# Constant products in TensorE's waits, and an earlier place for two bias products, in a graph network with attention and experts

### What does this kernel compute?

```python
x = x + _L0_gnn_ref(_layernorm(x), edge_index, L0_gnn_W, L0_gnn_b)      # relu(sum over edges of normalised x @ W + b)
x = x + _L0_ffn_ref(_layernorm(x)[None], ...)[0]                        # attention over 64 learnt slices, 8 heads
x = x + _L1_gnn_ref(_layernorm(x), edge_index, ...)                     # two hypergraph convolutions with prelu
x = x + _L1_ffn_ref(_layernorm(x)[None], ...)[0]                        # 8 experts, the two best per node
```

### What does the change do?

A function `idle_products(bank, count)` is added. It issues `count` products of `ident16` with `zero16`, 128 by 512 columns each, into a PSUM bank that holds nothing that is still to be read. It is called at eight places, with 147 products in all. The two bias products of the attention (L1402) are moved from behind its last transposes to ahead of the wait of those transposes. Nothing else changes on any engine.

```diff
+        def idle_products(bank, count):
+            for _ in range(count):
+                nc.tensor.matmul(ps[bank][:, :], ident16[:], zero16, start=True, stop=True)
...
             turn(0)
+            idle_products(4, 14)
             for n in range(NC):
                 pe.wait_ge(z_cp.sem, z_cp.at(n + 1))
...
+            idle_products(2, 7)
             pe.wait_ge(s_cd.sem, s_cd.at(2))
             for t in range(NPAIR):
                 last = nc.tensor.transpose(ps[2 + t // 2][...], tok[:, t, :], ident[:])
...
+            for b in range(2):
+                nc.tensor.matmul(ps[2 + b][:, :], eighth[:], bias[0:1, 1, :].unsqueeze(1).to_broadcast([1, 2, F]),
+                                 start=True, stop=False)
+            idle_products(4, 4)
             pe.wait_ge(s_cd.sem, s_cd.at(6))
             for t in range(NPAIR):
                 last = nc.tensor.transpose(ps[4 + t // 2][...], att[:, t, :], ident[:])
             last.then_inc(s_mm.sem, 1)
 
-            for b in range(2):
-                nc.tensor.matmul(ps[2 + b][:, :], eighth[:], bias[0:1, 1, :].unsqueeze(1).to_broadcast([1, 2, F]),
-                                 start=True, stop=False)
+            idle_products(6, 5)
             pe.wait_ge(s_cd.sem, s_cd.at(7))
...
                     pe.wait_ge(w_all.sem, 1)
                     for b in range(NSB):
                         for s in range(QB):
+                            if b == 0 and s == 0:
+                                idle_products(0, 6)
                             if b * QB + s + AHEAD < QUADS:
                                 quad_pe(pe, b * QB + s + AHEAD)
...
                     gate_logits(pe, q + 2)
+                    idle_products(7, 18)
                     for q in range(BATCHES - 3, BATCHES):
                         gate_turn(pe, q)
...
                 nc.tensor.matmul(ps[1][:, 0:NC * X], ones[:], pick.rearrange("p c e -> p (c e)"), ...)
+                idle_products(6, 75)
                 pe.wait_ge(e_dv.sem, 4)
                 for t in range(2 * NC):
                     last = nc.tensor.matmul(ps[5][:, 0:3 * HALVES], oh_lane[:, t, :], ...)
...
+                idle_products(6, 18)
                 turn(0)
                 for n in range(TILES):
```

### What did one profiled run look like?

How to read it: one execution, slowest core, us unless ns; L and a number is a source line. 1 busy time by engine, 2 the same in 40 slices (tenths; PEclk the granted TensorE clock), 3 DMA queues, 4 the chain that set the end, 5 groups by cost and what they waited for, 6 DMA issues and landing times. The chain is left out here.

```text
span 1345.5 us, 19575 instructions
## 1 busy us (share of the span) xinstructions
PE 1219.1 (91%) x7295; PEld 837.6 (62%) x7295; DVE 569.8 (42%) x1529; ACT 474.0 (35%) x1142; POOL 198.6 (15%) x201
## 2 busy tenths in 40 slices
PE   2399999979989999999999999999999627999995
PEld 1277777735547644457777544467777526888884
DVE  5878777567753512223333333222222461222221
ACT  5765666357743597740000010001222301222221
POOL 3000000023310000000000000000000005767673
PEclk8599999989999999999999999999999758999998
DMA  5231133400003054465655444576653154666662
GB/s 174 40 123 68 59 121 123 145 20 0 1 0 124 19 176 149 147 150 132 135 123 131 139 147 147 154 187 162 153 120 70 46 196 129 145 146 148 147 161 45
DMA packets 253596, 154.90 MB, mean 115 GB/s; under 512 B 172536, under 2 KB 242375, under 8 KB 253364
## 3 DMA queue, kind: packets, MB, share of 16 engines
q1 hardware_dynamic: 242420, 138.56, 37.0%
q0 software_dynamic: 11072, 14.97, 6.0%
HBM read 78.48 MB, written 35.00 MB: 84 GB/s over the span
## 5 line engine op out<-in xcount | busy, mean ns | idle before, releaser
L969 PE MATMUL bank<-weights,agg_in_out 128*128 128x320 f16 x2000 | 274.8, 299 | 0.0
L983 PE MATMUL bank<-weights 128*128 128x512 f16 x1250 | 270.9, 379 | 1.0 <-issue 0.9
L969 PEld LDWEIGHTS bank<-weights,agg_in_out 128*128 128x128 f16 x2000 | 195.7, 98 | 76.2
L983 PEld LDWEIGHTS bank<-weights 128*128 128x128 f16 x1250 | 121.8, 98 | 149.5 <-DVEq L1775 2.1
L1106 PE MATMUL bank<-weights,agg_in_out 128*128 128x320 f16 x1000 | 164.1, 300 | 0.0
L799 POOL TENSOR_TENSOR shift<-shift,rstd 128x5 f32<-128x5 f32 x15 | 3.7, 245 | 921.5 <-ACT rstd L804 921.5
L514 ACT CAST weights<-bank 128x500 f16<-128x500 f32 x160 | 114.4, 723 | 69.9 <-PE bank L503 69.9
L1106 PEld LDWEIGHTS bank<-weights,agg_in_out 128*128 128x128 f16 x1000 | 92.0, 98 | 26.6
L2229 PE MATMUL bank<-wk,weights 128*128 128x256 f32 (+1 forms) x512 | 104.9, 359 | 1.2 <-DVE wk L2275 0.9
L2244 PE MATMUL bank<-weights 128*128 x448 | 105.4, 384 | 0.4 <-ACT weights L2260 0.2
L2260 ACT ACTIVATE weights<-bank,weights 128x256 f32<-128x256 f32 (+1 forms) x128 | 50.3, 444 | 156.0 <-PE bank L2229 142.8
(11 more groups left out here) (353 smaller groups left out, 1420.4 us busy)
## 6 DMA issues: line engine op xcount, KB each, us to landing
weights<-counts_source_target SPq DMA_DIRECT2D x50, 800.0 KB, 4.6
counts_source_target<-weights SPq DMA_DIRECT2D x5, 4000.0 KB, 13.9
weights<-in_L_ffn_W SPq DMA_DIRECT2D x32, 512.0 KB
weights<-in_L_ffn_W SPq DMA_DIRECT2D x4, 1024.0 KB, 5.5
rows_and_gates<-normed SPq DMA_DIRECT2D x1, 3300.0 KB, 12.0
out<-residual SPq DMA_DIRECT2D x1, 3072.0 KB
residual<-in_x SPq DMA_DIRECT2D x4, 640.0 KB, 7.9
weights<-in_L_ffn_b SPq DMA_DIRECT2D x1, 1024.0 KB, 7.7
```

What stands on the lines that cost most here:

```text
L969: last = nc.tensor.matmul(bank, source[:, 5 * k + c, part * F + fh * P:part * F + fh * P + P], MB[:, k, c, h * HALF:(h + 1) * HALF], start ...
L983: last = nc.tensor.matmul(ps[j][:, :], MB[:, k, c, j * P:(j + 1) * P], source[:, 5 * k + c, :], start=(k == 0 and c == 0), stop=(k == 4 an ...
```

### How fast was the old version?

| what | value |
|---|---|
| median of 3 runs | 1347.27 us (1346.84 to 1347.62) |
| profiled execution, its own time | 1347.26 us |
| span of the profiled execution, first to last instruction | 1345.5 us |
| PE busy, share of the span | 1219.1 us, 91% |
| DVE / ACT / POOL busy | 42% / 35% / 15% |
| mean granted clock of PE | 0.949 |

### What happened to the run time?

Change in run time: -0.98%.

The changed kernel takes 1334.34 us (median; 1334.23 to 1335.45), the kernel before in the same session 1347.44 (1346.84 to 1348.27). The ratio is 0.9902, with a 95% interval of 0.9891 to 0.9914: 13.1 us less. The forecast was 1334.7.

The account below looks back on a forecast made before the run. TensorE, busy 91% of the span, was taken to bound the kernel, its work behind waits slowed by a low clock. Seven terms summed to 12.6 us: 1347.3 - 12.6 = 1334.7, range 1330.5 to 1341.

Parts of the forecast that it names:

- 1 quad 16: Quad 16: six products ahead bring its half-clock work to full clock; 1.0 us taken, bounds 0 and 1.4.
- 2 slices: Slices: fourteen products ahead speed the first logits, though 3.5 us stays empty; 1.0 us taken, bounds 0 and 1.9.
- 3 attention, first half: Attention's first half: seven products ahead let q, k and v take 2.8 us; 1.5 taken, bounds 0 and 1.6.
- 4 attention, second half: Attention's second half: earlier bias and constant products keep the last products at full clock; 3.7 us taken, full gain 4.1.
- 5 gate: Gate: eighteen products ahead speed the logits and last records; 2.0 us taken, bounds -2 (products cold) and 2.3.
- 6 routing: End of routing: seventy-five products ahead keep the 50 products at full clock; 2.3 us taken, bounds 0 and 2.3.
- 7 experts: Experts' first tile: eighteen products ahead speed transposes and first hidden products; 1.1 us taken, bounds -0.3 and 2.2.
- the waits hide them: All places: the added products fit in TensorE's waits if the clock is mostly up, so they cost nothing there.
- third rival: Products with zeros don't move the clock, so cold ones outlast routing, gate and experts waits: +14.6, 1361.9 us; chance 0.06.
- The full gain: First rival: the products hold the clock at all seven places, giving all 15.8 us: 1331.5; chance 0.10.
- second rival: The clock falls in the waits all the same; slices, experts and gate give nothing: 6.4 us, 1340.9; chance 0.20.
- A path that lies elsewhere: The clock is held, but VectorE and ScalarE are the path; only the earlier bias's 3.2 us counts: 1344.1; chance 0.04.

Follow-up runs that it names:

- second profile: The changed kernel run once more, unchanged, on the same chip as three later runs: 1334.7 us, ratio 0.9905.
- ramps: The changed kernel with its 147 constant products on a ramp of 0 to 127 times the same ramp, instead of identity times zeros: 1334.37 us.
- one-row run: The changed kernel with the same 147 products using one row of the identity and one row of zeros: 1360.45 us, ratio 1.0101.
- The run with 30 products: The changed kernel with 30 products instead of 14 at the slices, 36 new mid-routing, 32 instead of 18 at the experts: 1332.91 us.
- the earlier bias alone: The changed kernel without any of the 147 constant products, the two bias products staying at their earlier place: 1344.44 us, ratio 0.9979.
- the filled kernel: The changed kernel with 30 products instead of 14 at slices, 36 new mid-routing, 89 instead of 75 at routing's end, 29 instead of 18 at experts: 1331.52 us.

### Why was the prediction right, step by step?

The forecast of 12.6 us stands against 13.1 of the medians and 12.9 of the two spans (1345.5 and 1332.6). Each stage is measured between the same two instructions of both profiles, and once more in the changed kernel's second profile (span 1334.7, 10.8 less than before):

| step | taken (full) | measured | second profile | between |
|---|---|---|---|---|
| 1 quad 16 | 1.0 (1.4) | 1.1 | 1.3 | quad 16 to the first transposes of the slices |
| 2 slices | 1.0 (1.9) | 0.6 | 0.4 | these to the third block's logits |
| 3 attention, first half | 1.5 (1.6) | 1.6 | 1.6 | slices by `W_fx` to q by k |
| 4 attention, second half | 3.7 (4.1) | 4.3 | 2.6 | q by k to the next stage (that of before less that of after) |
| 5 gate | 2.0 (2.3) | 1.8 | 1.8 | first of these logits to the routing's two products |
| 6 routing | 2.3 (2.3) | 2.2, and 0.5 given back | 2.2, and 0.2 given back | the 50 products; then to the first tile's rows |
| 7 experts | 1.1 (2.2) | 0.9 | 0.1 | first tile's transposes to the second tile's hidden products |

The measured ones add up to 12.0 (0.5 taken off). Of the other 0.9, 0.6 is no effect of the change: quad 16 starts at 68.34 and not 69.00, but the quads of 60.66, ahead of any constant product, already stood at 60.05. In the second profile the seven add up to 9.8 only. So the mechanism, a filled wait and a higher clock in the work behind it, shows at all seven places of the first profile. That the sum came out within half a microsecond is in part luck: the forecast had no term for the front, and three of its terms (slices, attention's second half, experts) differ between two executions of one program by up to 1.7 us.

- *The premise* holds: constant products of zeros count as work for the clock, as ramps did. Quad 16's neighbours run at 1.00 0.6 us after its start (68.89 against 68.34); it was 2.8 before.
- *That the waits hide them* holds, by the brackets above, with one exception. At the gate the 18 products ran cold in part, 5.71 us and not 3.9, and the transposes follow without a gap. The bound of -2 was not reached: the logits of the last batches at 1.06 paid for it. The clock had fallen at 1051.92, at the products' beginning, and came back at 1055.34 during them. The bound itself seems too mild. In the one-row run, where all eighteen ran cold, the stretch from the first logits to the routing took 28.00 us, 3.6 more than before (24.37): that is the 3.4 us late of the same paragraph, and not its -2, nor the 2.1 of the third rival, for which it shows no working.
- *Slices, the term that was too large* (0.6 and not 1.0, in the second profile 0.4). 3.51 us stayed empty, and the clock fell at 277.10, 0.66 us into the logits. The run with 30 products and no empty time took 1.98 us for the same logits. So the reason given for halving it, that the clock may fall in the empty part, was borne out in six of eight profiles, where half was still too much; in the other two the clock held and the full gain came.
- *Attention, second half, the term that was too small, or too large.* The five products overran the copies as predicted (1.24 us for the 0.55), and the last ones took 1.89. The doubt about the one-row bias was well placed: the second profile lost the clock behind it.
- *Routing.* The 50 products took 3.80, and 2.2 came out of it. Whether the step "none of it is given back further on" failed is open: from the last of the 50 to the first tile's transposes it takes 9.46 us where it took 8.92, but 9.09 in the second profile, and 9.04 and 9.11 in the earlier bias alone and the run without fill at routing and experts, which have no constant products there. The expert weights and the gathers of rows share the transfers there, and an earlier gather may meet more of the weights; that cause is argued, not shown.
- *Rivals.* The full gain would have needed the slices and experts filled; the filled kernel, at 1331.5, gets there, though with 36 more products in the middle of the routing that the 15.8 didn't have. The clock did fall again at the experts and the slices, in part, which is the second rival at two of its places. Zeros that don't move the clock fall by the 50 products at 3.80 us and by the ramps. A path that lies elsewhere, with only the bias counting, falls by the earlier bias alone: 1344.4 us, 10.1 above the changed kernel.
- *The rule of the Trainium skill* in TensorE: Matmul & The Clock Gate, Part 1 (What's actually happening), that the ramp costs under 1% of a typical span, is not contradicted by what the runs won, if the bias is set apart: 13.1 - 3.3 = 9.8 us, 0.73%, and for the filled kernel 15.8 - 3.3 = 12.5 us, 0.93%. What the low clock costs in all no run shows, since 72 us at 0.50 are left in the changed kernel. The prediction set the cap of 15.8 against the rule, in which 3.2 belonged to the bias, so the two were never far apart.

### What carries over to other kernels?

Where TensorE waits several microseconds and the work behind the wait is on the path, look at the clock in that work; if it stands at the lower level, products of full height on constants, into a bank that nobody reads, can win back up to half of that work's time. Real work moved ahead of the wait wins as well, since it also leaves its old place (3.3 us here, by itself). Leave little gap at the end: in the profiles above, 2.8 to 3.5 us left empty behind a fill at the slices, the routing or the experts lost the clock in 13 of 16 waits, while 1.6 us or less at the routing kept it in all six, and 2.7 there in two. But size the fill for the execution with the lower clock where the wait's end is on the path, since a fixed count takes up to twice as long there (1.24 and 2.34 us for the five in the attention), and one that overran by 4.7 us lost about 6.

### What did the runs show of the hardware?

- Products of one row don't bring the clock up: 61 us at 0.50 with TensorE busy for 52 of them. Each takes 0.43 us there. At the slices the clock fell while they ran; in the attention's first half it stayed up over seven of them. Whether they hold it is open.
- Two kinds of data made no difference: 1334.37 us with ramps, 1334.34 with zeros.
- The same instructions lose the clock at one place in one execution and hold it in another. In the attention's second half this alone moves the time by 1.7 us; at the slices, behind the same fill and the same 3.51 us of waiting, the first logits took 1.98 us in two profiles and 3.04 to 3.65 in six. A single profile is one draw of this.
- A low clock is carried over a stage's border: left at 0.50 by the attention, the next stage lost another 1.7 and 2.1 us in two runs. Where the clock was up again before the border, as in the changed kernel's second profile, it lost nothing.
